# One bank for each gate and up product, and x loaded in two layouts

**Profiler page.** How to read it: one execution, slowest core, us unless ns; L and a number is a source line. 1 busy time by engine, 2 the same in 40 slices (tenths; PEclk the granted TensorE clock), 3 DMA queues, 4 the chain that set the end, 5 groups by cost and what they waited for, 6 DMA issues and landing times. The chain is left out here.

```text
span 1018.6 us, 22732 instructions
## 1 busy us (share of the span) xinstructions
PE 968.6 (95%) x9146; PEld 702.9 (69%) x9146; DVE 744.4 (73%) x1005; ACT 582.9 (57%) x792; POOL 423.3 (42%) x643
## 2 busy tenths in 40 slices
PE   5579899999999999999999999999999999999985
PEld 4466567767677787767777776777777677776545
DVE  4866667878787777778777787878778787877732
ACT  3225466556666655666665656666565666655672
POOL 4213334435354444435344353634444353542453
PEclk9879899999999999999999999999999999999999
DMA  8303224152343415234251524324252432522332
GB/s 249 133 4 112 78 87 149 58 172 91 113 147 107 158 59 169 86 131 146 90 157 57 169 87 145 131 99 149 81 163 75 153 116 100 158 96 79 128 110 87
DMA packets 83417, 119.20 MB, mean 117 GB/s; under 512 B 10864, under 2 KB 41328, under 8 KB 83312
## 3 DMA queue, kind: packets, MB, share of 16 engines
q1 hardware_dynamic: 83312, 117.73, 35.5%
HBM read 37.49 MB, written 25.69 MB: 62 GB/s over the span
## 5 line engine op out<-in xcount | busy, mean ns | idle before, releaser
L398 DVE TENSOR_REDUCE row_max<-bank 128x2 f32<-128x768 f32 (+3 forms) x352 | 387.3, 1123 | 50.9 <-PE bank L386 48.1
L442 ACT ACTIVATE probs<-bank 128x1024 f32<-128x1024 f32 x320 | 322.9, 1024 | 121.7 <-PE bank L435 114.1
L449 POOL TENSOR_SCALAR_AFFINE_SELECT probs<-probs 128x256 f32<-128x256 f32 (+1 forms) x448 | 190.8, 441 | 316.5 <-ACT probs L442 314.5
L332 POOL TENSOR_TENSOR h_lo<-h,h_hi 128x512 fp32r<-128x512 f32 x96 | 128.3, 1343 | 126.6 <-ACT h_hi L329 125.0
L467 PE MATMUL values<-probs,v 128*17 128x512 f32 (+3 forms) x2048 | 174.8, 442 | 1.4 <-POOL probs L449 1.4
L373 PE MATMUL bank<-k_stack,q_stack 64*128 64x128 f32 (+3 forms) x1024 | 161.4, 374 | 14.4 <-DVE h L320 10.3
L435 PE MATMUL bank<-q_stack,k_stack 64*128 64x512 f32 (+3 forms) x1024 | 144.9, 353 | 6.9 <-ACT probs L442 4.3
L373 PEld LDWEIGHTS bank<-k_stack,q_stack 64*128 64x128 f32 x1024 | 84.7, 189 | 84.0 <-DVE row_max L398 35.3
L435 PEld LDWEIGHTS bank<-q_stack,k_stack 64*128 64x128 f32 x1024 | 81.9, 186 | 58.0 <-issue 38.3
L386 PE MATMUL bank<-causal_mask,half_identities_bf 64*128 64x128 bf16 (+3 forms) x1408 | 103.0, 229 | 3.7 <-issue 3.7
L311 ACT ACTIVATE tanh<-bank 128x512 f32<-128x512 f32 x96 | 57.4, 598 | 84.3 <-PE bank L186 84.0
(11 more groups left out here) (101 smaller groups left out, 1629.9 us busy)
## 6 DMA issues: line engine op xcount, KB each, us to landing
k_stack<-qk_hi SPq DMA_DIRECT2D x64, 256.0 KB, 2.9
q_stack<-qk_hi SPq DMA_DIRECT2D x64, 256.0 KB, 2.5
scratch_o<-o SPq DMA_DIRECT2D x64, 256.0 KB, 2.3
x_in<-x SPq DMA_DIRECT2D x16, 512.0 KB, 4.7
k_stack<-qk_lo SPq DMA_DIRECT2D x32, 256.0 KB, 3.1
q_stack<-qk_lo SPq DMA_DIRECT2D x32, 256.0 KB, 2.6
o_compact<-scratch_o SPq DMA_DIRECT2D x32, 256.0 KB
o_reciprocals<-scratch_r SPq DMA_DIRECT2D x32, 256.0 KB
```

Of the source, the lines that this page charges most:

```text
L332: signal(e.tensor_tensor(r(HT[1][:, f:f + 2, :]).rearrange("p f s -> p (f s)"), HF[:, slot, :], HT[0][:, f:f + 2, :].rearrange("p f s -> p ...
L398: signal(e.tensor_reduce(rows, scores, axis=AX.X, op=ALU.max), "d_sm")
L442: signal(e.activation(PR[:, k % 4, :, :], both(banks), ACT.Exp, scale=SCALE_S), "d_ex")
L449: last = e.affine_select(out=diag, in_=diag, compare_op=ALU.is_ge, fill=0.0, base=0, pattern=[[0, many], [1, P]], channel_multiplier=-1)
```

**Timings so far.**

| | before |
|---|---|
| median of 3 runs | 1017.53 us (1014.78 to 1018.62) |
| profiled execution: its time, its span | 1020.29 us, 1018.6 us |
| TensorE (PE) busy | 968.6 us, 95% |
| VectorE (DVE) busy | 744.4 us, 73% |
| ScalarE (ACT) busy | 582.9 us, 57% |
| GpSimd (POOL) busy | 423.3 us, 42% |
| TensorE idle between 120 and 940 us, all its waits | 2.5 us |

**Reference program.**

```python
# x: (16, 512, 256), float32; 16 heads of 16; hidden size 768
xn = layernorm(x, eps=1e-5)
q, k, v = (proj(xn, W) for W in (Wq, Wk, Wv))
scores = einsum('bhsd,bhtd->bhst', q, k); scores = where(causal_mask, -inf, scores)
attn = softmax(scores / sqrt(16))
s = einsum('bse,fe->bsf', merge_heads(einsum('bhst,bhtd->bhsd', attn, v)), Wo)
gate, up = einsum('bsd,hd->bsh', xn, w_gate / 127), einsum('bsd,hd->bsh', xn, w_up / 127)
g = silu(einsum('bsh,dh->bsd', silu(gate) * up, w_down / 127))
out = x + s * g
```

**Patch.** Gate and up become two units, `gg` and `gu`, of one PSUM bank each; a unit of two banks may take any two. Three slots hold the gated values, in place of two for the tanh and two for the product. From batch 1 on x is loaded twice: with rows on partitions, for the statistics alone, and transposed (from a second copy in the memory, laid out by the host). Mean and reciprocal deviation are written to a scratch tensor and broadcast to all partitions by a transfer; GpSimd normalises the transposed x (`lb`), and ScalarE and VectorE split it from SBUF (`lx`). TensorE transposes batch 0 alone. The probabilities have five slots in place of four, the parts of q and k two slots in place of four, the values one in place of two. All three tables are new. Cut to its core (the tables of the head and the tail, and some renamed operands, are left out):

```diff
-PIECES = [[(0, 0, 0)], [(1, 0, 0)], [(0, 1, 0), (0, 3, 384)], [(1, 1, 0), (1, 3, 384)], [(0, 2, 0), (1, 2, 256)]]
-RELEASED = dict(tr="d_xl", qk="d_ql", v="d_v", gu="d_h", dn="d_g", op="d_y", mt="d_nml", sm="d_sm", st="d_ex")
-WIDTH = dict(tr=2, qk=1, v=1, gu=2, dn=1, op=1, mt=1, sm=2, mk=2, st=2)
+PIECES = [[(0, 0, 0)], [(1, 0, 0)], [(0, 3, 384), (0, 1, 0)], [(1, 3, 384), (1, 1, 0)], [(0, 2, 0), (1, 2, 256)]]
+RELEASED = dict(tr="d_xl", qk="d_ql", v="d_v", gg="d_a", gu="d_h", dn="d_g", op="d_y", mt="d_nml", sm="d_sm", st="d_ex")
 RING = 7
+SLOTS = 5
+SCORES = 20
 
 
 def table(text):
 
     units = [u.split() for u in text.split(",")]
-    return [(kind, int(ahead), int(k), tuple(range(int(at[0]), int(at[0]) + WIDTH[kind])) if at else ()) for kind, ahead, k, *at in units]
+    return [(kind, int(ahead), int(k), tuple(int(c) for c in "".join(at))) for kind, ahead, k, *at in units]
 
 
 HEAD = table("""
...
 PERIOD = table("""
-    st 0 4 1, ls 1 0, sm 0 18 3, mk 0 18 3, sm 0 19 5, mk 0 19 5, pv 0 1, os -1 0, st 0 5 0, qk 1 2 3, ls 1 1, sm 0 20 0,
-    od -1 1, st 0 6 5, mk 0 20 0, or -1 1, dn 0 1 2, st 0 7 5, sm 0 21 3, pv 0 2, mk 0 21 3, ld 2 0, sm 1 0 0, mk 1 0 0,
-    ob -1 1, xr -1 0, st 0 8 5, pv 0 3, sm 1 1 3, on -1 1, mk 1 1 3, gu 1 0 5, mt 0 1 0, gu 1 1 3, sm 1 2 5, st 0 9 1,
-    mk 1 2 5, pv 0 4, sm 1 3 3, ls 1 2, mk 1 3 3, hs 1 0, sm 1 4 0, mk 1 4 0, os -1 1, hs 1 1, v 1 0 2, qk 1 3 5, st 0 10 2,
-    st 0 11 0, ls 1 3, op -1 0 4, st 0 12 2, sm 1 5 5, mk 1 5 5, pv 0 5, sm 1 6 0, mk 1 6 0, st 0 13 2, sm 1 7 5, mk 1 7 5,
-    od 0 0, pv 0 6, sm 1 8 0, st 0 14 2, la 2 0, mk 1 8 0, st 0 15 4, pv 0 7, gu 1 2 2, sm 1 9 5, st 0 16 0, hs 1 2,
-    mk 1 9 5, op -1 1 4, pv 0 8, sm 1 10 1, mk 1 10 1, sm 1 11 5, mk 1 11 5, st 0 17 3, pv 0 9, sm 1 12 1, mk 1 12 1, lb 2 0,
-    st 0 18 3, st 0 19 5, dn 1 0 0, gu 1 3 5, mt 1 0 1, gu 1 4 3, hs 1 3, v 1 1 0, hs 1 4, on 0 0, sm 1 13 5, or 0 0,
-    sm 1 14 1, ob 0 0, zr 0 0, mk 1 13 5, mk 1 14 1, gu 1 5 3, tr 2 0 5, st 1 0 0, pv 0 10, pv 0 11, st 1 1 2, sm 1 15 0,
-    mk 1 15 0, qk 2 0 4, st 1 2 5, sm 1 16 1, mk 1 16 1, qk 2 1 0, st 1 3 3, sm 1 17 5, mk 1 17 5, pv 1 0, hs 1 5""")
+    ld 2 0, on 0 0, zr 0 0, ob 0 0, pv 0 11, sm 1 16 45, lt 2 0, st 1 1 01, la 2 0, st 1 2 23, mk 1 16 45, lm 2 0, gg 1 3 6,
+    os 0 0, lc 2 0, gu 1 2 1, gg 1 4 2, st 1 3 34, pv 1 0, st 1 4 56, sm 1 17 01, st 1 5 34, mk 1 17 01, od 0 1, gu 1 3 2,
+    sm 1 18 56, mk 1 18 56, hs 1 2, sm 1 19 01, st 1 6 34, mk 1 19 01, lb 2 0, pv 1 1, pv 1 2, sm 1 20 23, mk 1 20 23,
+    st 1 7 56, sm 1 21 01, mk 1 21 01, pv 1 3, st 1 8 23, or 0 1, st 1 9 45, ob 0 1, gg 1 5 6, lx 2 0, gu 1 4 0, gu 1 5 3,
+    dn 1 0 1, hs 1 3, mt 1 1 5, qk 2 0 2, on 0 1, hs 1 4, gg 2 0 0, qk 2 1 6, gu 2 0 5, hs 1 5, gg 2 1 1, qk 2 2 0, ls 2 0,
+    os 0 1, dn 1 1 6, gu 2 1 5, ls 2 1, st 1 10 12, st 1 11 34, pv 1 4, pv 1 5, sm 2 0 01, mk 2 0 01, ls 2 2, sm 2 1 56,
+    st 1 12 34, mk 2 1 56, op 0 0 2, sm 2 2 34, sm 2 3 01, mk 2 2 34, mk 2 3 01, qk 2 3 6, ls 2 3, op 0 1 2, hs 2 0,
+    sm 2 4 34, st 1 13 01, od 1 0, sm 2 5 56, mk 2 4 34, mk 2 5 56, v 2 0 2, sm 2 6 34, mk 2 6 34, st 1 14 01, sm 2 7 56,
+    mk 2 7 56, pv 1 6, sm 2 8 34, mk 2 8 34, st 1 15 12, xr 1 0, sm 2 9 56, mk 2 9 56, pv 1 7, st 1 16 34, sm 2 10 01,
+    mk 2 10 01, or 1 0, pv 1 8, sm 2 11 56, st 1 17 23, mk 2 11 56, mt 2 0 0, gg 2 2 1, sm 2 12 34, st 1 18 56, mk 2 12 34,
+    hs 2 1, v 2 1 2, st 1 19 01, sm 2 13 56, mk 2 13 56, pv 1 9, sm 2 14 23, mk 2 14 23, sm 2 15 01, st 2 0 56, mk 2 15 01,
+    pv 1 10""")
 
...
+        XTR = sb("x_transposed", [P, KT, S])
+        ROWS = sb("mean_and_rstd", [P, S, 2])
...
-        PR = sb("probs", [P, 4, 2, 512])
-        O = sb("o", [P, 2, S])
+        PR = sb("probs", [P, SLOTS, 2, 512])
+        O = sb("o", [P, S])
...
-        T = sb("tanh", [P, 2, 2 * HALF])
-        HF = sb("h", [P, 2, 2 * HALF])
+        T = sb("gated", [P, 3, 2 * HALF])
...
         def u_ld(en, e, beta, par, k, banks, prev):
             if en == "sp":
-                after(e, "f_tr", beta - 1, 0)
-                e.dma_start(XIN[:], x[beta].rearrange("(t p) e -> p t e", p=P)).then_inc(s_x, 16)
+                if beta == 1:
+                    after(e, "f_tr", 0, 1)
+                after(e, "d_ln", beta - 1, 0)
+                e.dma_start(XIN[:], x[beta].rearrange("(t p) e -> p t e" if beta == 0 else "(p t) e -> p t e", p=P)).then_inc(s_x, 16)
 
         def u_xr(en, e, beta, par, k, banks, prev):
             if en == "sp":
@@ -212,6 +219,7 @@
                     last = e.bn_stats(STATS[:, t, :], XIN[:, t, :])
                 signal(last, "d_ln")
                 after(e, "d_ln", beta, 0)
+                wait(e, s_mr, 16 * (beta - 1))
                 for t in range(TT):
                     last = e.bn_aggr(MV[:, t, :], STATS[:, t, :])
                 signal(last, "d_ln")
@@ -219,35 +227,69 @@
                 signal(e.tensor_scalar_add(VAR[:], MV[:, :, 1], EPS), "d_ln")
             elif en == "pool":
                 after(e, "d_ln", beta, 2)
-                signal(e.tensor_tensor(RSTD[:], VAR[:], MINUS_HALF[:], ALU.pow), "d_rs")
+                wait(e, s_mr, 16 * (beta - 1))
+                signal(e.tensor_tensor(MV[:, :, 1], VAR[:], MINUS_HALF[:], ALU.pow), "d_rs")
+
+        def u_lm(en, e, beta, par, k, banks, prev):
+            if en == "sp":
+                after(e, "d_rs", beta, 0)
+                e.dma_start(scratch_m.rearrange("(p t) j -> p t j", p=P), MV[:]).then_inc(s_mr, 16)
+
+        def u_lc(en, e, beta, par, k, banks, prev):
+            if en == "sp":
+                wait(e, s_mr, 16 * beta)
+                after(e, "d_xn", beta - 1, 0)
+                e.dma_start(ROWS[:], scratch_m.rearrange("(o s) j -> o s j", o=1).to_broadcast([P, S, 2])).then_inc(s_bc, 16)
+
+        def u_lt(en, e, beta, par, k, banks, prev):
+            if en == "sp":
+                after(e, "d_xl", beta - 1, 1)
+                e.dma_start(XTR[:], xT[beta].rearrange("(k p) s -> p k s", p=P)).then_inc(s_xt, 16)
 
         def u_lb(en, e, beta, par, k, banks, prev):
-            if en == "dve":
-                after(e, "d_rs", beta, 0)
+            if beta == 0 and en == "dve":
+                after(e, "d_rs", 0, 0)
                 for t in range(TT):
-                    last = e.tensor_scalar(XIN[:, t, :], XIN[:, t, :], MV[:, t, 0:1], RSTD[:, t:t + 1],
+                    last = e.tensor_scalar(XIN[:, t, :], XIN[:, t, :], MV[:, t, 0:1], MV[:, t, 1:2],
                                            ALU.subtract, ALU.mult)
                 signal(last, "d_xn")
+            elif beta > 0 and en == "pool":
+                wait(e, s_xt, 16 * beta)
+                wait(e, s_bc, 16 * beta)
+                mean, rstd = [ROWS[:, :, j].rearrange("p (o s) -> p o s", o=1).to_broadcast([P, KT, S]) for j in range(2)]
+                signal(e.tensor_tensor(XTR[:], XTR[:], mean, ALU.subtract), "d_xm")
+                after(e, "d_xm", beta - 1, 0)
+                signal(e.tensor_tensor(XTR[:], XTR[:], rstd, ALU.mult), "d_xn")
+
+        def u_lx(en, e, beta, par, k, banks, prev):
+            if en == "act":
+                after(e, "d_xn", beta, 0)
+                for name, last in (("f_qk", 3), ("f_v", 1), ("f_gg", FT - 1), ("f_gu", FT - 1)):
+                    after(e, name, beta - 1, last)
+                e.activation(r(XT[0][:]).rearrange("p k s -> p (k s)"), XTR[:].rearrange("p k s -> p (k s)"), ACT.Copy)\
+                 .then_inc(sems["d_xh"], 2)
+            elif en == "dve":
+                after(e, "d_xh", beta, 1)
+                e.tensor_tensor(r(XT[1][:]), XTR[:], XT[0][:], ALU.subtract).then_inc(sems["d_xl"], 2)
 
         def u_tr(en, e, beta, par, k, banks, prev):
             if en == "pe":
                 after(e, "d_xn", beta, 0)
                 prev(e)
-                for kt in range(KT):
-                    for t in range(TT):
-                        last = e.transpose(PS[:, banks[kt], t * P:(t + 1) * P], XIN[:, t, kt * P:(kt + 1) * P], IDF[:])
+                for t in range(TT):
+                    last = e.transpose(PS[:, banks[0], t * P:(t + 1) * P], XIN[:, t, k * P:(k + 1) * P], IDF[:])
                 signal(last, "f_tr")
             elif en == "act":
-                after(e, "f_tr", beta, 0)
-                signal(e.activation(r(XT[0][:]), both(banks), ACT.Copy), "d_xh")
-            elif en == "dve":
-                after(e, "d_xh", beta, 0)
-                signal(e.tensor_tensor(r(XT[1][:]), both(banks), XT[0][:], ALU.subtract), "d_xl")
+                after(e, "f_tr", beta, k)
+                signal(e.activation(r(XT[0][:, k, :]), PS[:, banks[0], :], ACT.Copy), "d_xh")
+            elif en == "dve":
+                after(e, "d_xh", beta, k)
+                signal(e.tensor_tensor(r(XT[1][:, k, :]), PS[:, banks[0], :], XT[0][:, k, :], ALU.subtract), "d_xl")
 
         def u_qk(en, e, beta, par, k, banks, prev):
             w, m = "kqkq"[k], k // 2
             if en == "pe":
```

(131 more changed lines are left out.)

52 lines of the change are left out of this document (16 added, 36 removed).

**Forecast.** The prediction took TensorE to bound the kernel: 1017.5 us less 14.6 for transposes and 13 for switches gave 990, plus 2 for waits made 992 us, range 975 to 1010.

**Outcome.** New time over old: 0.959, so faster.

The changed kernel takes 975.1 us, the median of 4 runs (971.6 to 978.4), against 1016.2 us (1014.8 to 1018.6) for the kernel before beside it: a ratio of 0.959 (0.955 to 0.963), 41 us less. The 975.1 us lie at the lower edge of the range forecast (975 to 1010). The profiled executions have spans of 1018.6 and 976.6 us, 42.0 us apart.

The account below looks back on a forecast made before the run.

Parts of the forecast that it names:

- first two terms: On TensorE: eight transposes leave each of 15 batches, 14.6 us; five fewer matmul-kind switches a period, some 13 us over 13 periods.
- the matmuls are otherwise the same in number: On TensorE: apart from the transposes that leave, the change keeps the number of matmuls; no time was assigned.
- GpSimd's two new passes would be hidden: On GpSimd: two added passes over 128x1024 elements, 5.4 us a batch, expected hidden behind a long run of full-array products.
- the strongest way to the other side: GpSimd's passes delay masking, x arrives late: 5.4 us in TensorE's path in 15 batches, about 1071 us; slower outcome's chance 0.08.
- The step that failed: Head and tail, before and behind the periods: order changes, but taken as even, with no term of more than a few us.
- 2 us for new waits: Whole kernel: an allowance of 2 us added for a wait or two that the new order brings.

**Why the prediction was right on the periods and wrong on the head and the tail.**

The main cause of the measured outcome is that TensorE, which sets the time, has less to do in every period: 58.80 us a period became 56.92. Two parts of it are measured. With the eight transposes a batch alone put back, the kernel took 988.2 us in place of 975.1: 13.1 us. With five more switches a period (a switch is going into a run of full-array products, or of values, among the scores, and out again), and the same instructions, it took 997.3 us; less the waits which that order also brought, a switch cost 0.19 us, 12.5 us in all. With the mask matmuls and score pieces in their old order it took 975.3 us, so this third difference in the periods carries nothing. The freed banks and the added slots were not tested alone; between 200 and 900 us TensorE waited for nothing before the change, so there they can have paid only through the order that they allow.

The prediction's first two terms were these, and they were sized well: 14.6 us for the transposes (0.97 us in 15 batches) and 13 us for the switches (five of about 0.2 us in 13 periods), 27.6 us together. TensorE's work at its steady price, with each matmul charged its mean distance to the next start in the middle periods, fell by 28.4. Its sentence that the matmuls are otherwise the same in number was off by eight: 9034 are left of 9146, 112 fewer with 120 transposes gone, as the changed head reads later the flag that shortens gate and up products; that is 0.9 us. The Trainium skill says, in TensorEngine Tiling (Array Packing), section Key Properties, that changing the tiling mode drains TensorE. A price of 0.19 us a switch agrees with that; what TensorE does in that time no trace here shows.

That GpSimd's two new passes would be hidden was right. They took 4.87 us a batch, estimated at 5.4, and TensorE waited for masked probabilities for 1.6 us in the 700 us between 200 and 900 us. So the strongest way to the other side, in which these passes stand in TensorE's path in every batch and the kernel takes 1071 us, did not come about: it needed the probabilities' masking to come late, and the table has the passes ahead of a run of full-array products that needs none.

The step that failed was to take the head and the tail (the tables run once before and once after the periods) as even. Beyond TensorE's work at its steady price the head took 8.9 us less and the tail 4.7 us less, 13.6 us together, where the prediction had nothing. It also added 2 us for new waits, which the 28.4 us are net of. With the 0.8 us by which the periods gave more, that is the distance from the 25.5 us forecast to the 42.0 us between the two profiled executions.

With the first part of the head in its old order, all else as changed, the kernel took 983.6 us: 8.5 us come from the order of the head. Over the first 120 us TensorE was then idle for 28.8 us in place of 26.0, and at the lower clock for 31 us in place of 20. In the kernel before the change the same stretch had 31.5 us idle and 26 at the lower clock, so the run does not lose its time in the same parts as the old kernel did. The profile before showed that there was something to win: from 30 to 60 us TensorE was busy for 18.1 us at a granted clock of 0.71, where in the middle it was busy all the time. A stretch like that is no constant; a new table for it is a term of the sum, with a wide range, and not zero.

Two things stay open. With the tail in its old order the kernel took 978.6 us, 2.3 us more by the ratios and not clear of the noise, so the tail's cause is shown at most in part. And moving VectorE's statistics of batch 1 behind the first row maxima, in the old head, changed nothing (983.5 us): which step of the head's order brings the 8.5 us is not shown. The traces point at VectorE's reductions for the flag, which in the old order stand ahead of a product that TensorE waits for until 49.3 us (3.5 to 4.0 us idle), and in the new order stand where TensorE has other work; no run moved them alone. Transposes, switches and the head's order add up to 13.1 + 12.5 + 8.5 = 34 of the 41 us.
